# A pairwise-interaction tower: the contraction of tile i-2 ahead of the interaction of tile i

**Trace summary.** One profiled execution on the slowest core, in us unless ns is written; L12 is line 12 of the kernel. 1 busy time (PEld: TensorE's weight loads), 2 busy tenths in 40 slices (PEclk: granted clock), 3 DMA queues, 4 the chain that ended last, 5 costly groups with the idle time before them and its releaser, 6 DMA issues.

```text
span 676.6 us, 11287 instructions
## 1 busy us (share of the span) xinstructions
PE 636.9 (94%) x4788; PEld 187.5 (28%) x4788; DVE 531.1 (78%) x497; ACT 291.5 (43%) x226; POOL 428.1 (63%) x452
## 2 busy tenths in 40 slices
PE   2879999979999999999999999999999999999978
PEld 0332232322222232222222332222222322222222
DVE  1967868775898888888788888888888898897940
ACT  4345649681103892754804883745801300000022
POOL 5777777777777777777777777777777774000000
PEclk9988999998999999999999999999999999999988
DMA  6973030300130012040003013000000000000000
GB/s 165 232 182 62 15 78 15 76 14 14 26 64 15 14 23 69 15 76 14 14 15 75 16 33 60 13 15 14 15 14 15 14 15 10 0 1 1 2 0 0
DMA packets 23162, 25.53 MB, mean 38 GB/s; under 512 B 7932, under 2 KB 17496, under 8 KB 22984
## 3 DMA queue, kind: packets, MB, share of 16 engines
q1 hardware_dynamic: 8312, 17.02, 11.1%
q0 software_dynamic: 14336, 7.37, 6.5%
q10 hardware_dynamic: 464, 0.42, 0.2%
HBM read 24.77 MB, written 0.01 MB: 37 GB/s over the span
## 4 chain that ended last, share of the span: by engine, by line
PE 64%; POOL 25%; issue 8%; DVE 1%; DMA 1%; ACT 1%; DVEq 0%; POOLq 0%
PE t_ps L558 26%; POOL x_nat L298 25%; PE h_ps L571 22%; PE misc_ps L534 5%; PE misc_ps L606 4%; PE misc_ps L543 2%; PE misc_ps L597 1%; PE t_ps L606 1%; PE t_ps L597 1%; PE misc_ps L614 1%; DVE products L467 1%; DMA ids_sb<-in_ids 0%; DVE sq_sb L473 0%; DMA x_nat<-in_tbl,ids_sb 0%; ACT z_cat L375 0%
## 5 line engine op out<-in xcount | busy, mean ns | idle before, releaser
L467 DVE TENSOR_TENSOR products<-t_ps,windows 128x1024 f32<-128x1024 f32 (+1 forms) x440 | 491.4, 1169 | 101.1 <-PE t_ps L558 100.7
L298 POOL DMA_INDIRECT x_nat<-in_tbl,ids_sb x448 | 427.9, 955 | 139.9 <-issue 136.2
L558 PE MATMUL t_ps<-windows,w_sb 32*128 32x512 f32 x1680 | 294.4, 645 | 10.9 <-ACT windows L354 7.4
L571 PE MATMUL h_ps<-products,dw_sb 128*16 128x512 f32 x1680 | 232.8, 602 | 0.0
L558 PEld LDWEIGHTS t_ps<-windows,w_sb 32*128 32x128 f32 x1680 | 93.9, 184 | 154.2 <-issue 93.0
L336 ACT ACTIVATE one_hot<-hot_ids_h,c_sb 125x2048 bf16<-125x2048 f16 x54 | 107.5, 1991 | 2.1 <-PE misc_ps L534 1.2
L341 ACT ACTIVATE one_hot<-one_hot 125x2048 bf16<-125x2048 bf16 x54 | 103.0, 1908 | 1.2
L534 PE MATMUL misc_ps<-one_hot,hot_parts 125*32 125x512 bf16 x1152 | 85.6, 397 | 7.6 <-DVE one_hot L453 7.6
L571 PEld LDWEIGHTS h_ps<-products,dw_sb 128*16 128x16 f32 x1680 | 28.6, 94 | 169.0 <-DVE products L467 97.1
L348 ACT ACTIVATE windows<-misc_ps 128x512 f32<-128x512 f32 x12 | 7.2, 597 | 111.8 <-PE misc_ps L534 111.8
L534 PEld LDWEIGHTS misc_ps<-one_hot,hot_parts 125*32 125x32 bf16 x1152 | 36.1, 100 | 66.3 <-issue 43.6
(11 more groups left out here) (35 smaller groups left out, 99.4 us busy)
## 6 DMA issues: line engine op xcount, KB each, us to landing
hot_ids_sb<-in_hot_ids SPq DMA_DIRECT2D x9, 1024.0 KB
x_nat<-in_tbl,ids_sb POOLq DMA_INDIRECT x448
products<-in_tbl SPq DMA_DIRECT2D x12, 125.0 KB
w_sb<-in_w_rows SPq DMA_DIRECT2D x1, 1088.0 KB, 18.4
dw_sb<-in_dw SPq DMA_DIRECT2D x4, 210.0 KB, 16.7
w_sb<-in_w_rows SPq DMA_DIRECT2D x1, 832.0 KB, 11.7
dw_sb<-in_dw SPq DMA_DIRECT2D x4, 168.0 KB
w_sb<-in_w_rows SPq DMA_DIRECT2D x1, 640.0 KB, 22.2
```

The source lines that it names most:

```text
L298: pool.indirect_dma_start(x_nat[:, g - HOT_GROUPS, t, f * E:(f + 1) * E], None, tables[ORDER[len(HOT) + at]][:, :], bass.IndirectOffsetOnA ...
L467: dve.tensor_tensor(products[:, m % RING, first:2, :], t_ps[:, m % SLOTS, first:2, :], window(b, w).unsqueeze(1).broadcast_to([P, 2 - firs ...
L558: last = pe.matmul(t_ps[:, m % SLOTS, s % 2, :], w_sb[s * E:(s + 1) * E, i * P:(i + 1) * P], window(b, g)[s * E:(s + 1) * E, :], start=Tru ...
L571: last = pe.matmul(h_ps[QUAD * s:QUAD * s + D, :], dw_sb[:, UNITS_BEFORE[i] + at, :], products[:, m % RING, s % 2, :], start=(i == int(s = ...
```

**Starting point.**

| what | before |
|---|---|
| time, median of 3 runs (lowest to highest) | 681.39 us (678.88 to 681.48) |
| profiled execution: time, span | 679.39 us, 676.6 us |
| PE busy | 636.9 us (94% of the span) |
| VectorE busy | 531.1 us (78%) |
| GpSimd busy | 428.1 us (63%) |
| ScalarE busy | 291.5 us (43%) |
| chain that ended last, by engine | PE 64%, GpSimd 25%, issue 8% |
| interaction (L558) PE busy; idle before it | 294.4 us; 10.9 us, 7.4 of it until windows (L354) |
| contraction (L571) PE busy; idle before it | 232.8 us; 0.0 us |
| product (L467) VectorE busy; idle before it | 491.4 us; 101.1 us, 100.7 of it until t_ps (L558) |

**Computes.**

```python
e = jnp.stack([tbl_0[ids[:, 0]], ..., tbl_39[ids[:, 39]]], axis=1)   # 2048 x 40 x 32
xi = e[:, idx_i, :]                      # 780 pairs i < j
xj = e[:, idx_j, :]
t = jnp.einsum('bpe,pef->bpf', xi, W)    # W: 780 x 32 x 32
p = jnp.einsum('bpf,bpf->bp', t, xj)
h = p @ dense_w + dense_b                # 780 -> 16
z = (h - mu) * rsqrt(var + 1e-3) * gamma + beta
h = concatenate([z, dense_ctx], axis=1)  # 16 + 16
h = maximum(h @ W_top1 + b_top1, 0)      # 32 -> 512
h = maximum(h @ W_top2 + b_top2, 0)      # 512 -> 256
y = h @ W_top3                           # 256 -> 1
```

**Patch.** In each tile the call of `contract` for tile i-2 stands ahead of the call of `interact` for tile i. The look-up, the transposition and the perceptron's stage stay at the end of the tile. No wait, no buffer and no other engine's program is touched.

```diff
             for b in range(BLOCKS):
                 for i in range(NT):
-                    interact(b, i)
                     if i >= CONTRACT_LAG:
                         contract(b, i - CONTRACT_LAG)
                     elif b:
                         contract(b - 1, NT + i - CONTRACT_LAG)
+                    interact(b, i)
                     if i in bites(b):
                         look_up(b + 1, *bites(b)[i])
                     if i in transposes(b):
```

**After the run.** New time over old: 1.0037, so close to no change.

The changed kernel takes 682.78 us (median of 20 runs, 681.00 to 684.09) against 680.04 us before (20 runs, 678.37 to 682.47). The ratio is 1.0037, with an interval of 1.0027 to 1.0048: 2.7 us slower. The profiled execution took 682.77 us, its span is 681.0 us.

A forecast was written before the change was run, and what follows sets the result against it. GpSimd's gathers were taken to bound up to about 228 us, then PE in tiles with a look-up (2.70 us) and VectorE in plain tiles (2.29 us). With nothing removed or added, the forecast was 681.8 us, range 677 to 687.

The forecast's parts named there:

- Gathers set the end up to 228 us, and savings ahead of that become a longer wait: Up to about 228 us: GpSimd's gathers bound; PE savings, such as part of 7.4 us of window waits, lengthen the gather wait.
- only the 450 us behind the gather count: After about 228 us: only this part of the kernel was taken to decide whether the change gains or loses time.
- A tile with a look-up keeps its 2.70 us in the new order: Tiles with a look-up: PE bounds with interaction 1.07, contraction 0.98, look-up 0.65; 2.70 us in either order, against VectorE's 2.36.
- In a plain tile VectorE bounds at 2.29 us and is fed with 0.04 us to spare: Tiles without a look-up: VectorE needs 2.29 us, PE 2.05; the new order still feeds VectorE in time, by 0.04 us only.
- the loop from product to contraction to interaction to product: Plain tiles, new order: contraction 0.98, interaction's start to VectorE's 1.17, PE release and restart 0.1; 2.25 us in all.
- the time from the interaction's start to VectorE's: Plain tiles: 1.17 us, read from 402.94 to 404.11 us, one term of the 2.25 us.
- The 0.1 us for releasing PE: Plain tiles: estimated time to release and restart PE, one term of the 2.25 us.
- the strongest way to slower: Some 100 tiles behind 228 us: 0.06 us more loop, or a costlier look-up, adds 0.05 us each, about 5 us; 686 us.
- Nothing is added at the end, since the last contraction waits for the last product: End of the kernel: the last contraction still waits for the last product, so the path gains and loses nothing.
- within 0.5%: Whole kernel: time changes by no more than 0.5%, chance 0.60; faster beyond that 0.14, slower beyond that 0.26.

**Why the prediction was right, and what it missed.**

**The main cause.** The change costs 2.7 us (680.04 to 682.78 us). PE saves time where a gather sets the pace, then stands still for 11.1 us and not 1.4, and finds its clock at half when it goes on. With the granted clock at 0.51 over 230 to 237 us, the transposes, two contractions, an interaction and a stage of the perceptron took 6.52 us. With 11 extra matmuls ahead of the gather wait the clock stayed at 1.00, the same work took 3.69 us, and the kernel took 680.24 us, ratio 0.9997 (0.9976 to 1.0019). The difference is 2.83 us. All else behind the gather balances to 0.06 us: the stretch from the transposes to the last copy out of PSUM took 421.03 us before and 420.97 us with the new order and PE kept busy. The Trainium skill, page "TensorE: Matmul & The Clock Gate", section "Part 1: The HAM clock gate (the "warmup" mystery)", puts it so: "the default state is throttled, and activity releases the throttle", at half rate. The profile agrees with 0.50 over 225 to 230 us with PE idle, and 1.00 from 240 us on.

**Gathers set the end up to 228 us, and savings ahead of that become a longer wait.** Right as far as it goes. PE came to the gather at 230.83 - 11.1 = 219.7 us and not at 229.17 - 1.4 = 227.8 us: 8.1 us saved, none of it kept. Part of it is what the change does at a group's first tile in block 0. There PE used to stand still while ScalarE copied the new window out; now a contraction fills that time. The profile puts the gap shown here down to issue, and the next of this kind, 0.69 us ahead of 73.07 us, to the window. PE's timeline, the kernel before (57 to 64 us) and after (57 to 61 us):

```profile
60.34 0.66 PE L543 MATMUL misc_ps<-c_sb,x_nat 128*128 128x128 f32 x4
61.73 1.14 PE L558 MATMUL t_ps<-windows,w_sb 32*128 32x512 f32 x8 [0.73 <-issue]
```

```profile
57.11 0.66 PE L543 MATMUL misc_ps<-c_sb,x_nat 128*128 128x128 f32 x4
57.70 1.05 PE L571 MATMUL h_ps<-products,dw_sb 128*16 128x512 f32 x8
58.68 1.14 PE L558 MATMUL t_ps<-windows,w_sb 32*128 32x512 f32 x8
```

From the transposes to the interaction passed 1.39 us, and 1.57 us now with a contraction of 0.98 us among them: 0.80 us won. From the first of the seven such groups to the first transposes of block 1 the lead grows from 60.34 - 57.11 = 3.2 us to 209.08 - 201.04 = 8.0 us. The first 3.2 us are there before any of these gaps. The step that failed is the sentence that only the 450 us behind the gather count. It took a wait for free. An idle PE that waits longer also starts slower, and that is what the time shows.

**A tile with a look-up keeps its 2.70 us in the new order.** Right: 2.69 us, with the look-up at 0.76 and the contraction at 0.86 us in place of 0.65 and 0.98.

**In a plain tile VectorE bounds at 2.29 us and is fed with 0.04 us to spare.** The mechanism was right, the loop from product to contraction to interaction to product, and its size was off. I put it at 2.25 us; the pairs of products now start 2.36 and 2.28 us apart (633.12, 635.48, 637.76), 2.32 us in the mean, 0.03 us over the 2.29 us that VectorE alone needs. The term that was too small is the time from the interaction's start to VectorE's: I took 1.17 us from a tile with a look-up, and here it is 1.24 and 1.26 us (634.24 to 635.48, 636.50 to 637.76). The 0.1 us for releasing PE was an estimate that no row gave. Over the last ten tiles this costs 0.30 us (22.33 to 22.63 us), and in the 35 tiles of block 3 ahead of them 0.50 us were lost, which were not traced to this loop. It did not cost 5 us over some 100 tiles, the strongest way to slower that I named; in blocks 1 and 2 nothing was lost in the steady tiles.

**Nothing is added at the end, since the last contraction waits for the last product.** Right but for the 0.30 us of the loop: VectorE's idle time ahead of the last ten tiles is 2.21 us before and 2.19 us after. What was overlooked is a gain. Ahead of these tiles VectorE has run empty, and one contraction stands ahead of the interaction that feeds it, in either order. With the old order put back in these ten tiles alone there is none: the idle time fell to 1.34 us and the products took 22.33 us again. The kernel took 680.89 us, ratio 1.0002 (0.9985 to 1.0018); in its profile 1.15 us of the gain lies in this stretch, and 1.49 us in a clock that came back sooner, which the edit does not explain.

**A gain that was not forecast pays for the slower loop.** Where an interaction of only three row strips is followed at once by a perceptron stage of 32 rows, as now in tile 9 of blocks 1 and 3, the two overlap. With the clock at 1.00 the pair took 1.07 us in block 1. The transposes, two interactions, two contractions and the stage take 234.26 - 229.50 = 4.76 us in the new order and 234.76 - 229.17 = 5.59 us in the old one: 0.83 us less. In block 3 it is 0.79 us at the same tiles, by VectorE's product starts. In block 2 the two do not overlap, as the stage starts behind the interaction; what held it back was not traced. The kernel after, block 2:

```profile
385.03 1.06 PE t_ps L558 x6
386.09 0.09 issue
386.18 1.09 PE misc_ps L597 x2
```

With the old order in block 0 alone the same happens in block 1 (0.07 us of issue, then 1.09 us), and that kernel's stretch is 1.12 us longer for it. The Trainium skill, same page, section "Part 3: Packing small matmuls — row/col tiling", says that matmuls on different 32-row strips of the array run concurrently; the profile agrees with these 1.07 us.

**The sum.** 681.8 us was forecast with a range of 677 to 687, and 682.78 us was measured; "within 0.5%" was the likeliest class, and the ratio is 1.0037. The time came as near as it did partly by luck: the forecast stood 0.4 us above the 681.39 us that three runs of before gave, 20 runs gave 680.04 us, and the change measured is 2.7 us. The balance behind the gather was forecast as about zero, and without the clock it is 420.97 against 421.03 us. The missing term is the 2.83 us of slow clock. With the old order put back behind the gather alone the loss stays (682.84 us, ratio 1.0029, 1.0011 to 1.0046, slow clock 2.96 us), so it does not come from the order in the tiles behind it. With the old order in block 0 alone PE no longer waits for the gather at all, and the slow clock is gone from the profile: 422.09 us behind the gather against 423.80. Its time, 682.14 us, ratio 1.0007 (0.9986 to 1.0028), is too spread to show that by itself.

**What to carry to other kernels.**

Time saved on TensorE ahead of a transfer that sets the pace is not neutral: a longer wait can return work at half clock, and here it turned a saving of 8 us into a loss of 2.8. Look at the granted clock just behind the longest wait before calling a saving absorbed. When two stages are swapped, look also for the place where the next engine has run empty: whatever stands ahead of its feed there is paid in full. One order up to that place and the other behind it was 0.85 us quicker there than either order throughout.

**What was not expected of the hardware.**

- The return of the clock differs between kernels that do the same at this place, in one profile each. After a wait of 11.1 us it cost 2.83 us, after one of 13.8 us 2.96 us, and after one of 13.6 us only 1.34 us.
- An interaction on three row strips and a 32-row stage of the perceptron took 1.07 us together at a granted clock of 1.00, no longer than a full interaction alone.
- Block 0 shows a second trace of the clock. In the two kernels with the old order there PE's granted clock over 50 to 57 us was 0.63 and 0.52, in the four with the new order 1.00. What of PE's earlier arrival comes from this was not tried.
